# A low-rank feed-forward phase: the norm on ScalarE, the ranks read on VectorE, statistics a sequence ahead

**Profiler page.** How to read it: one execution, slowest core, us unless ns; L and a number is a source line. 1 busy time by engine, 2 the same in 40 slices (tenths; PEclk the granted TensorE clock), 3 DMA queues, 4 the chain that set the end, 5 groups by cost and what they waited for, 6 DMA issues and landing times. The chain is left out here.

```text
span 4154.3 us, 63909 instructions
## 1 busy us (share of the span) xinstructions
PE 3591.4 (86%) x23104; PEld 2809.2 (68%) x23167; DVE 2390.1 (58%) x5772; ACT 2202.4 (53%) x3846; POOL 2005.3 (48%) x1823
## 2 busy tenths in 40 slices
PE   6699999996777577767999999999999599999998
PEld 5355555564555366655777777777777488888887
DVE  2577777774666577763544455445554476345554
ACT  1355555664555466654555545555555244456664
POOL 4666777740223155542433443334433365717775
PEclk9799999998888799987999999999999799999999
DMA  4455555552221211111000000000000243534442
GB/s 76 97 119 117 123 121 117 117 117 60 65 62 61 72 36 41 41 46 39 11 11 11 21 11 11 11 16 17 11 11 6 103 151 112 65 101 146 165 142 86
DMA packets 191474, 285.27 MB, mean 69 GB/s; under 512 B 24929, under 2 KB 172456, under 8 KB 182456
## 3 DMA queue, kind: packets, MB, share of 16 engines
q1 hardware_dynamic: 173800, 211.84, 20.3%
q0 software_dynamic: 17360, 69.34, 5.4%
HBM read 189.32 MB, written 93.39 MB: 68 GB/s over the span
## 5 line engine op out<-in xcount | busy, mean ns | idle before, releaser
L717 DVE CUSTOM_DVE_ANT_0 att_masked<-att_ps_s,att_mask_wide 128x512 f32<-128x512 f32 (+3 forms) x1024 | 453.4, 484 | 136.8 <-PE att_ps_s L835 109.6
L595 ACT ACTIVATE att_weights<-att_ps_t 128x512 f32<-128x512 f32 x640 | 365.4, 598 | 202.6 <-PE att_ps_t L852 201.8
L2793 ACT ACTIVATE moe_hid<-moe_ps_hid,moe_b_col 128x512 f32<-128x512 f32 x264 | 181.7, 688 | 303.6 <-PE moe_ps_hid L85 303.6
L83 PE MATMUL moe_ps_out<-moe_w_hi,moe_hid_hi 128*128 128x256 f32 x1056 | 303.0, 287 | 31.4 <-DVE moe_hid_lo L2908 31.3
L2908 DVE TENSOR_TENSOR moe_hid_lo<-moe_hid,moe_hid_hi 128x512 fp32r<-128x512 f32 x264 | 201.0, 766 | 183.1 <-ACT moe_hid_hi L2796 179.6
L85 PE MATMUL moe_ps_out<-moe_w_hi,moe_hid_lo 128*128 128x256 f32 x1056 | 299.3, 283 | 0.0
L84 PE MATMUL moe_ps_out<-moe_w_lo,moe_hid_hi 128*128 128x256 f32 x1056 | 298.6, 283 | 0.0
L850 PE MATMUL att_ps_t<-att_q_rows,att_k_rows 98*128 98x512 bf16 (+3 forms) x1024 | 278.1, 311 | 1.2 <-ACT att_weights L595 1.2
L835 PE MATMUL att_ps_s<-att_k_rows,att_q_rows 96*128 96x512 bf16 (+3 forms) x1024 | 255.0, 311 | 18.5 <-DMA att_k_rows<-att_heads 15.1
L1916 POOL TENSOR_TENSOR ssm_a_tri_hi<-ssm_triangles,ssm_a_hi 128x512 fp32r<-128x512 f32 x128 | 142.8, 1115 | 242.9 <-DVE ssm_a_lo L2177 154.3
L1407 POOL TENSOR_TENSOR ffn_sq_acc<-ffn_sq_acc,ffn_hid_sq 128x512 f32<-128x512 f32 x112 | 158.1, 1412 | 180.1 <-ACT ffn_hid_sq L1462 177.4
(11 more groups left out here) (395 smaller groups left out, 11335.0 us busy)
## 6 DMA issues: line engine op xcount, KB each, us to landing
att_heads<-att_head_split SPq DMA_DIRECT2D x64, 384.0 KB, 2.5
att_k_rows<-att_heads SPq DMA_DIRECT2D x192, 128.0 KB, 7.4
att_q_rows<-att_heads SPq DMA_DIRECT2D x32, 384.0 KB, 4.6
h<-att_h SPq DMA_DIRECT2D x16, 512.0 KB, 5.8
att_q_rows<-att_heads SPq DMA_DIRECT2D x32, 256.0 KB, 5.4
attended<-att_xb SPq DMA_DIRECT2D x16, 512.0 KB, 2.9
mlp_x<-attended SPq DMA_DIRECT2D x16, 512.0 KB, 5.8
mlp_res<-h SPq DMA_DIRECT2D x16, 512.0 KB, 5.2
```

Source lines behind the costliest of these rows:

```text
L83: pe.matmul(out, w_hi, x_hi, start=first, stop=False, skip_group_check=shared_bank)
L595: act.activation(weights[:, n % PT_SLOTS, :], ps_t[:, n % BANKS_T, :], ACT.Exp).then_inc(exp_done, 1)
L717: done = dve.tensor_tensor_reduce(masked[:, n % 3, at:at + size], bank[:, at:at + size], mask_wide[:, SEQ - size:SEQ], 1.0, -3.0e38, ALU.a ...
L2793: act.activation(hid[:, h % RING, :], ps_hid[:, h % RING, :], ACT.Relu, bias=b1_col[:, n % 3, k:k + 1])
```

**Timings so far.**

| | us |
|---|---|
| time, median of 3 runs | 4160.19 (4158.6 to 4165.61) |
| the profiled execution's own time | 4156.06 |
| its span | 4154.3 |
| TensorE matmul busy | 3591.4 (86%) |
| VectorE busy | 2390.1 (58%) |
| ScalarE busy | 2202.4 (53%) |
| GpSimd busy | 2005.3 (48%) |
| mean granted TensorE clock | 0.928 of full |

**Computes.**

```python
h = hidden_states + attn_out
x2 = _layernorm(h, ln2_g, ln2_b)
hmid = jax.nn.gelu(x2 @ fc1_U @ fc1_V + fc1_b, approximate=True)
mlp_out = hmid @ fc2_U @ fc2_V + fc2_b
return h + mlp_out      # the tower adds its own h to this
```

**Change tried.** ScalarE now applies the norm, as rstd * x + (-mean * rstd), with the shift made by GpSimd in two more small operations, at chunks 0 and 1. The two ranks' high halves, and the first rank's bias, are now made by VectorE straight from PSUM, and the full-precision copy `m1` is gone. VectorE takes the statistics of sequence s + 2 in chunk 6 of sequence s, where it took those of s + 1 in chunk 0. The transposes move from chunks 3 and 4 to 1 and 2, and the first rank is read behind chunk 6. GpSimd's part of the norm goes behind its residual additions, and the load of the next rows goes ahead of the store.

```diff
@@ -901,9 +901,10 @@
     K = F // P
     RING, PS_RING = 4, 2
     FINISH_AT = 3
-    NORM_WITH = [0, 2]
-    TURN_AT = [3, 4]
-    RANK_AT = 5
+    APPLY_AT = [0, 1]
+    TURN_AT = [1, 2]
+    RANK_AT, RANK_TAKE_AT = 5, 6
+    STATS_AT = 6
     TAKE_AT = [min(k + LOOKAHEAD, K - 1) for k in TURN_AT]
     assert R == P
 
...
...
@@ -1013,14 +1017,14 @@
                 sp.dma_start(tiles_of(x_out, s), y[:, slot]).then_inc(y_stored.sem, 16)
 
             def step(s, slot, first, last):
+                if not (isinstance(s, int) and s + 2 >= SEQS):
+                    wait_alone(sp, alone_sp, xn_done.sem, xn_done.at(s, TT))
+                    wait_alone(sp, alone_sp, x_added.sem, x_added.at(s, 1))
+                    load_x(s + 2, slot)
                 if not first:
                     store(s - 1, 1 - slot)
                     if not (isinstance(s, int) and s + 1 >= SEQS):
                         load_res(s + 1, 1 - slot)
-                if not (isinstance(s, int) and s + 2 >= SEQS):
-                    wait_alone(sp, alone_sp, xn_done.sem, xn_done.at(s, TT))
-                    wait_alone(sp, alone_sp, x_added.sem, x_added.at(s, 1))
-                    load_x(s + 2, slot)
 
             over_steps(sp, step, 3)
             store(SEQS - 1, (SEQS - 1) % 2)
@@ -1033,22 +1037,29 @@
             pool.wait_ge(consts_in, 16 * CONSTS)
 
             def norm(s):
+                if s:
+                    wait(pool, xn_done, s - 1, TT)
                 wait_alone(pool, alone_pool, moments_done.sem, moments_done.at(s, TT))
                 pool.tensor_scalar(var_eps[:, :], moments[:, :, 1], LN_EPS, None, ALU.add).then_inc(eps_added.sem, 1)
+                pool.tensor_scalar(neg_mean[:, :], moments[:, :, 0], -1.0, None, ALU.mult).then_inc(neg_mean_done.sem, 1)
                 wait(pool, eps_added, s, 1)
                 pool.tensor_tensor(rstd[:, :], var_eps[:, :], minus_half[:, :], ALU.pow).then_inc(rstd_done.sem, 1)
+                wait(pool, neg_mean_done, s, 1)
+                wait(pool, rstd_done, s, 1)
+                pool.tensor_tensor(shift[:, :], neg_mean[:, :], rstd[:, :], ALU.mult).then_inc(shift_done.sem, 1)
 
             norm(0)
+            norm(1)
 
             def step(s, slot, last):
-                if not last:
-                    norm(s + 1)
                 res_loads.wait(pool, s, slot)
                 x_loads.wait(pool, s, slot)
                 pool.tensor_tensor(res[:, slot], res[:, slot], x[:, slot], ALU.add).then_inc(x_added.sem, 1)
                 wait(pool, x_added, s, 1)
                 pool.tensor_tensor(res[:, slot], res[:, slot], fc2_b_all[:, :].unsqueeze(1).broadcast_to([P, TT, D]),
                                    ALU.add).then_inc(biased.sem, 1)
+                if s + 2 < SEQS:
+                    norm(s + 2)
 
             over_sequences(pool, step)
 
@@ -1063,15 +1074,17 @@
                 wait(act, turned, s, f + 1)
                 act.activation(xT_hi[:, f, :], ps_turn[:, :], ACT.Copy).then_inc(turn_hi.sem, 1)
 
-            def take_m1(s):
-                wait(act, m1_summed, s, 1)
-                act.activation(m1[:, :], ps_m1[:, :], ACT.Identity, bias=rank_bias[:, 0:1])
-                act.activation(m1_hi[:, :], ps_m1[:, :], ACT.Identity, bias=rank_bias[:, 0:1]).then_inc(m1_hi_done.sem, 1)
-
+            def normalise(s, tiles):
+                wait(act, shift_done, s, 1)
+                if s:
+                    wait(act, turned, s - 1, FB)
+                for t in tiles:
+                    act.activation(xn[:, t, :], x[:, s % 2, t, :], ACT.Identity, bias=shift[:, t:t + 1],
+                                   scale=rstd[:, t:t + 1]).then_inc(xn_done.sem, 1)
+
+            normalise(0, range(TT))
             for f in range(FB):
                 turn(0, f)
-            act.wait_ge(w_ready, 5)
-            take_m1(0)
 
             def step(s, slot, last):
                 for k in range(K):
@@ -1082,13 +1095,12 @@
                     wait(act, hid_used, s, k + 1 - RING)
                     act.activation(hid_hi[:, k % RING, :], ps_hid[:, k % PS_RING, :], ACT.Gelu_apprx_tanh,
                                    bias=fc1_b[:, k:k + 1]).then_inc(hid_act.sem, 1)
+                    if k in APPLY_AT and not last:
+                        n = APPLY_AT.index(k)
+                        normalise(s + 1, range(2 * n, 2 * n + 2))
                     for f in range(FB):
                         if k == TAKE_AT[f] and not last:
                             turn(s + 1, f)
-                    if k == K - 1 and not last:
-                        take_m1(s + 1)
-                wait(act, hid_used, s, K)
-                act.activation(m2_hi[:, :], ps_m2[:, :], ACT.Copy).then_inc(m2_hi_done.sem, 1)
 
             over_sequences(act, step)
 
@@ -1107,33 +1119,32 @@
                 dve.wait_ge(halves_hi, i + 1)
                 dve.tensor_tensor(flat(lo), flat(src), flat(hi), ALU.subtract).then_inc(w_ready, 1)
 
-            def norm_part(s, slot, n):
-                if n == 0:
-                    x_loads.wait(dve, s, slot)
-                    for t in range(TT):
-                        dve.bn_stats(stats[:, t, :], x[:, slot, t, :]).then_inc(stats_done.sem, 1)
-                    wait_alone(dve, alone, stats_done.sem, stats_done.at(s, TT))
-                    for t in range(TT):
-                        dve.bn_aggr(moments[:, t, :], stats[:, t, :]).then_inc(moments_done.sem, 1)
-                if n == 1:
-                    wait(dve, rstd_done, s, 1)
-                    for t in range(TT):
-                        dve.tensor_scalar(xn[:, t, :], x[:, slot, t, :], moments[:, t, 0:1], rstd[:, t:t + 1],
-                                          ALU.subtract, ALU.mult).then_inc(xn_done.sem, 1)
+            def norm_stats(s):
+                x_loads.wait(dve, s, s % 2)
+                for t in range(TT):
+                    dve.bn_stats(stats[:, t, :], x[:, s % 2, t, :]).then_inc(stats_done.sem, 1)
+                wait_alone(dve, alone, stats_done.sem, stats_done.at(s, TT))
+                if s:
+                    wait(dve, shift_done, s - 1, 1)
+                for t in range(TT):
+                    dve.bn_aggr(moments[:, t, :], stats[:, t, :]).then_inc(moments_done.sem, 1)
 
             def turn(s, f):
                 wait(dve, turn_hi, s, f + 1)
                 dve.tensor_tensor(xT_lo[:, f, :], ps_turn[:, :], xT_hi[:, f, :], ALU.subtract).then_inc(turn_lo.sem, 1)
 
             def take_m1(s):
+                wait(dve, m1_summed, s, 1)
+                dve.tensor_scalar(m1_hi[:, :], ps_m1[:, :], rank_bias[:, 0:1], None, ALU.add).then_inc(m1_hi_done.sem, 1)
                 wait(dve, m1_hi_done, s, 1)
-                dve.tensor_tensor(m1_lo[:, :], m1[:, :], m1_hi[:, :], ALU.subtract).then_inc(m1_split.sem, 1)
-
-            for n in range(2):
-                norm_part(0, 0, n)
+                dve.scalar_tensor_tensor(out=m1_lo[:, :], in0=ps_m1[:, :], scalar=rank_bias[:, 0:1], in1=m1_hi[:, :],
+                                         op0=ALU.add, op1=ALU.subtract).then_inc(m1_split.sem, 1)
+
+            norm_stats(0)
             for f in range(FB):
                 turn(0, f)
             take_m1(0)
+            norm_stats(1)
 
             def finish(s, slot):
                 wait(dve, biased, s, 1)
@@ -1151,13 +1162,15 @@
                                       ALU.subtract).then_inc(hid_split.sem, 1)
                     if k == FINISH_AT and not first:
                         finish(s - 1, 1 - slot)
-                    if k in NORM_WITH and not last:
-                        norm_part(s + 1, 1 - slot, NORM_WITH.index(k))
+                    if k == STATS_AT and s + 2 < SEQS:
+                        norm_stats(s + 2)
                     for f in range(FB):
                         if k == TAKE_AT[f] and not last:
                             turn(s + 1, f)
-                if not last:
-                    take_m1(s + 1)
+                    if k == RANK_TAKE_AT and not last:
+                        take_m1(s + 1)
+                wait(dve, hid_used, s, K)
+                dve.tensor_copy(m2_hi[:, :], ps_m2[:, :]).then_inc(m2_hi_done.sem, 1)
                 wait(dve, m2_hi_done, s, 1)
                 dve.tensor_tensor(m2_lo[:, :], ps_m2[:, :], m2_hi[:, :], ALU.subtract).then_inc(m2_split.sem, 1)
 
```

More of the change, by code:

```diff
@@ L941, in mlp_phase @@
         rstd = sb("rstd", [P, TT])
+        neg_mean, shift = sb("neg_mean", [P, TT]), sb("shift", [P, TT])
         xn = sb("xn", [P, TT, D])
         xT_hi, xT_lo = sb("xT_hi", [P, FB, SEQ], F32R), sb("xT_lo", [P, FB, SEQ], F32R)
-        m1, m1_hi, m1_lo = sb("m1", [P, SEQ]), sb("m1_hi", [P, SEQ], F32R), sb("m1_lo", [P, SEQ], F32R)
+        m1_hi, m1_lo = sb("m1_hi", [P, SEQ], F32R), sb("m1_lo", [P, SEQ], F32R)
         m2_hi, m2_lo = sb("m2_hi", [P, SEQ], F32R), sb("m2_lo", [P, SEQ], F32R)
@@ L963, in mlp_phase @@
         rstd_done = signal("rstd_done", 1)
+        neg_mean_done = signal("neg_mean_done", 1)
```

(1 more changed line is left out.)

**Predicted.** It set TensorE's 15.3 us a sequence at full clock as the floor, with sequences near 19 us. Removing 7.1 us and giving back 3.0 left 4.1, times 16 sequences 66 us: 4094 us, range 4052 to 4130.

**After the run.** Run time went down by 1.3%.

The changed kernel takes 4105.67 us (median of 4 runs, 4102.16 to 4114.01) against 4160.69 us before (median of 4 runs): ratio 0.9871, 95% interval 0.986 to 0.9883, or 55 us less. The profiled execution of the changed kernel was the slowest of its four, 4114.01 us, with a span of 4112.2 us; the one of the kernel before took 4156.06 us.

A forecast was written before the change was run, and what follows sets the result against it.

The forecast's parts named there:

- taking the normalisation off VectorE: Low-rank phase: VectorE's four normalisations, 5.53 us, hold up hid_lo; moving them removes most of 7.1 us a sequence.
- Idle time of TensorE: Before the down product behind hid_lo: a 4.64 us wait a sequence goes, about 3.0 us of new waits come back.
- The two new waits: TensorE waits about 1.5 us for hid_lo(7) behind chunk 6's statistics and rank passes, about 1.5 us before the second transpose.
- The half clock: Matmuls behind the 4.64 us gap run a few us at half speed, costing about 2.5 us more a sequence, an estimate.
- Sixteen times the gain of a middle sequence: Low-rank phase: 4.1 us gained in each of 16 sequences, 66 us in all.
- the collision's return: Turn between sequences: GpSimd's additions stretch rank and hid_lo passes, all 7.1 us return, near 4208 us; 0.03 for slower.

**Why the prediction was right.**

The forecast was 4094 us in a range of 4052 to 4130; measured were 4105.67 us, 55 us less than before where 66 were forecast.

**The main cause.** The kernel before let GpSimd's two residual additions, 2.4 us each, start together with VectorE's four normalisations. Each addition stopped one normalisation for as long as it ran (5.53 us for four, against 1.38 us when nothing ran on GpSimd), the low half of a hidden chunk stood behind them, and TensorE idled 4.64 us in nearly every sequence and then ran some us at half clock. With the additions cut to 4 columns and nothing else changed, the kernel before took 4067.8 us in place of 4162.4: the collision was worth 95 us. (The cut also shortens GpSimd's own work and lets rows load earlier; with all arithmetic kept, moving the additions alone brought 65 us.) The change ends it by moving both parties. That is the whole of its gain: with the additions cut in both kernels the changed one is the slower by 32 us (4099.6 against 4067.8 us), the cost of its other moves.

**Which part earned it.** The forecast held that taking the normalisation off VectorE removes the loss. It named the right loss, but the move to ScalarE was not needed to end it: with VectorE applying the norm in the changed kernel the time was 4100.7 us, no more than the changed kernel's 4105.7, and the phase took 312.8 against 314.8 us. What sufficed was the order on GpSimd. Moving only its two additions ahead of the next variance in the kernel before gave 4095.0 us, 65 us off and more than the whole change. Whether the norm on ScalarE alone would have sufficed too was not tried.

**Idle time of TensorE: right.** The forecast took 4.6 us of wait off a sequence and gave 3.0 back, 1.6 net. In the 13 sequences behind the first, measured idle time fell from 5.7 to 3.8 us, 1.9 net. The two new waits that were named are there, each forecast at 1.5 us: 1.77 us before the last down product, behind statistics and rank passes, and 1.45 us before the second transpose, behind the finish of the last sequence. Both are causes and not only labels. With the finish one chunk later the kernel took 4088.3 us, with the rank read behind the last low half 4090.6 us, 17 and 15 us less; of the second, about a third came with a clock of 1.00 throughout.

**The half clock: mis-sized.** The return to full clock was to give 2.5 us a sequence, by which TensorE's busy time would fall from 17.8 to 15.3 us. In the 13 sequences it fell from 18.06 to 16.33 us, 1.7 us. This term of the sum is what failed. Two things made it less. The floor was set too low, by multiplying the busy time with the mean clock: at a granted clock of 1.00 the changed kernel is busy 15.85 us of a sequence, and the kernel before without its additions 16.0 us. And the changed kernel does not stay at full clock. First a sequence of it at 1.00, then two stretches of 20 us with the waits of 1.45 and 1.77 us in both:

```profile
1195.09:1214.83 19.74, 15.85 (x75) 12.05 (x74) 13.90 (x24) 12.86 (x22) 6.42 (x7) 1.00 0.27 80
...
1120.00:1140.00 20.00, 16.09 (x77) 12.25 (x76) 14.01 (x25) 12.98 (x23) 6.43 (x6) 1.00 0.26 79
1140.00:1160.00 20.00, 16.79 (x76) 13.43 (x75) 13.66 (x24) 12.82 (x23) 6.39 (x6) 0.91 0.25 80
```

**Sixteen times the gain of a middle sequence: too much.** The forecast multiplied its 4.1 us a sequence by 16. The 13 sequences behind the first gained 3.6 us each, 47 us. The first gained 1.5 us (22.1 to 20.6 us), the last but one 2.8 us, and the last, which has no norm of a next sequence, lost 0.4 us. So the phase gave 51.3 us of the 66 forecast; half of the gap is the 0.5 us that each middle sequence gained less, half these three. It also began 3.6 us later, so it ended 47.7 us earlier. The two profiled executions differ by 42 us, the medians by 55. What the 55 have over the 47.7 is not the phase's doing and not the forecast's: it lies within the scatter of what runs behind it (12.6 us), and that part of the agreement is luck.

**The argument against the collision's return: wrong, though the chance given was fair.** The forecast said that GpSimd's additions would fall on the turn between sequences, and gave it little weight because the low-half passes had a mean of 689 ns before. That mean proved nothing. Before, the additions overlapped only normalisations in all sequences but the last, and there the stretch was to be seen already. The low halves of a chunk and of the first rank at that place (VectorE, then GpSimd), and the low halves of all chunks, in the kernel before:

```profile
1381.29 1.59 DVE L1150 TENSOR_TENSOR mlp_hid_lo<-mlp_hid,mlp_hid_hi 128x512 fp32r<-128x512 f32 x1 [0.67 <-ACT mlp_hid_hi L1083]
1383.68 1.96 DVE L1130 TENSOR_TENSOR mlp_m_lo<-mlp_m,mlp_m_hi 128x512 fp32r<-128x512 f32 x1 [0.81 <-ACT mlp_m_hi L1069]
...
1379.93 2.40 POOL L1048 TENSOR_TENSOR mlp_res<-mlp_res,mlp_x 128x1024 f32<-128x1024 f32 x1 [7.72 <-DMA mlp_res<-h]
1382.40 2.69 POOL L1050 TENSOR_TENSOR mlp_res<-mlp_res,mlp_fc_b_all 128x1024 f32<-128x1024 f32 x1
...
L1150 DVE TENSOR_TENSOR mlp_hid_lo<-mlp_hid,mlp_hid_hi x128: 657/684/1587, 1031.6 to 1397.7; 128x512 fp32r<-128x512 f32 x128
```

In the changed kernel the first low-half pass of a sequence meets the second addition and takes up to 2.6 us. It costs nothing that can be seen: TensorE has 1.5 us of output products and an up product queued in front of it, the passes that read PSUM at that moment are not stopped, and the 0.6 us that TensorE still waits come off its later wait before the second transpose (1.45 us then, up to 2.1 us where it did not wait the 0.6). The phase takes 314.8 us with the additions and 316.6 us without, the latter at a lower clock.

**Rows ahead of the store.** That this load order matters was neither forecast nor tried. It stays open, as does the share of each of the remaining moves in the 32 us beyond the two waits that were priced.

**What to carry to other kernels.**

When one VectorE group shows a median far below its mean (407 ns against 1443 here), find the instructions that ran long and look for a GpSimd instruction over the same time before moving any work: here one move in GpSimd's order was worth more than re-dealing the norm over three engines. When work is put elsewhere, check who reads a buffer between two writers of it; the 1.45 us transpose wait could be read from the order alone. A mean is no evidence against a collision: a group of 128 passes had a mean of 689 ns and a maximum of 1587, and the maximum was the collision. And a wait that is taken away can come back in front of a later instruction of the same engine, as 0.6 us did here; what an edit is worth is read from the length of the sequence.

**What the runs showed of the hardware.**

- A GpSimd addition with both inputs in SBUF stopped some VectorE instructions for as long as it still had to run, and left others alone. Stopped were `tensor_scalar` from SBUF to SBUF (0.41 to 2.5 us) and `tensor_tensor` with two SBUF inputs (0.69 to between 0.8 and 2.6 us, by how much of the addition was left). Not stopped were, in the changed kernel, `tensor_tensor` with one of its inputs in PSUM (0.69 us beside the addition of 1193.34 us) and ScalarE's activation (two in 1.09 us). The Trainium skill, "SBUF — State Buffer", section "Who interferes with whom", says that VectorE with two SBUF inputs contends with a GpSimd instruction that reads SBUF, that VectorE with at most one SBUF input outside its 2-port modes does not, and that ScalarE never waits. It names `tensor_scalar` among the operations that can enter such a mode, in which whoever issues first has the shared ports for the whole instruction and the other is blocked. The traces here agree: the `tensor_scalar` from SBUF to SBUF, with its one SBUF input, was stopped like the one with two (2.47 us in place of 0.41). No row names the mode.
- A stopped instruction shows as a long one, not as idle time in front of it. The stop also goes the other way: in the kernel with the additions moved ahead, the second addition took 2.73 us in place of 2.34, having started at 1155.39 us while the rank's low half ran until 1155.87 us (1154.03 + 1.84).
- In the kernel before, the granted clock fell to its lower level (0.50) while TensorE stood idle in the 4.64 us gap: it was 1.00 from 1202 to 1204 us, 0.68 from 1204 to 1206, 0.50 from 1206 to 1210, and 1.00 again from 1212. It stayed at 1.00 with gaps of 0.3 to 0.7 us (the kernel before with its additions cut) and, in the one execution profiled, with gaps of 0.3 to 1.6 us (the rank read behind the last low half), both behind the first sequence. With gaps of 1.8 and 1.45 us it fell in some 20 us stretches (0.91) and not in others (1.00).
